# Cross-attention prologue with K of two batches first, fills moved, and a new layout of the maxima steps over the tile slots

### What does this kernel compute?

```python
def _L0_xattn_ref(query, key, value, mask, Wq, bq, Wk, bk, Wv, bv, Wo, bo):   # key = value = ctx_1024
    q = _split_heads(query @ Wq.T + bq)
    k = _split_heads(key @ Wk.T + bk)
    v = _split_heads(value @ Wv.T + bv)
    scores = jnp.einsum('bhqd,bhkd->bhqk', q, k) / math.sqrt(DH)
    scores = jnp.where(mask[:, None, :, :], scores, jnp.float32(1e-09))
    attn = jax.nn.softmax(scores, axis=-1)
    x = jnp.einsum('bhqk,bhkd->bhqd', attn, v)
    x = x.transpose(0, 2, 1, 3).reshape(query.shape[0], -1, H * DH)
    return x @ Wo.T + bo
...
x = x + _L0_xattn_ref(_layernorm(x, axis=-1), ctx_1024, ctx_1024, mask, ...)
x = x + _L0_attn_ref(_layernorm(x, axis=-1), ...)
x = x + _L0_ffn_ref(_layernorm(x, axis=-1), ...)
```

### What was edited?

In the prologue all four K chunks of batch 0 are projected ahead of the query transposes, each into a bank of its own, and K of batch 1 is projected, split, written and read ahead of the loop. The fill of key tile 0 moves ahead of the normalisation's GpSimd steps; that of key tile 1 becomes a ScalarE copy at the start; `qc` is filled in two parts, the second inside the loop after K of batch 2; the fills of `qe` and `mzero` move to the other branch. The mask check is cut into four pieces on VectorE and four on ScalarE that stand between the query groups. The second part of the queries is stored before the branch and loaded at position 14, the late weights at position 40. In the loop the maxima steps are laid out differently, the output "o" moves from offset 24 to 25 (slot 11 to 12), and where the maxima row "m" is due the maxima steps are issued before it.

```diff
@@ -72,9 +72,9 @@
         self.stats, self.mv = sb("stats", [P, NT, 6], F32), sb("mv", [P, NT, 2], F32)
         self.eps_t, self.expo, self.rstd = sb("eps_t", [P, NT], F32), sb("expo", [P, NT], F32), sb("rstd", [P, NT], F32)
         self.rest = sb("rest", [P, 512], F32)
-        self.q_parts = room["q_parts"]
-        self.fmin, self.fsum = sb("fmin", [P, 1], F32), sb("fsum", [P, 1], F32)
-        self.ok_a, self.ok = sb("ok_a", [P, 1], F32), sb("ok", [P, 1], F32)
+        self.q_first, self.q_rest = room["q_first"], room["q_rest"]
+        self.fmin, self.fsum = sb("fmin", [P, 4], F32), sb("fsum", [P, 4], F32)
+        self.ok_a, self.ok_b, self.ok = sb("ok_a", [P, 4], F32), sb("ok_b", [P, 4], F32), sb("ok", [P, 1], F32)
         self.x_in = [sem("x_in0"), sem("x_in1")]
         self.w_in, self.mask_in = sem("w_in"), sem("mask_in")
...
@@ -108,9 +109,9 @@
         sp.wait_ge(self.split, 4 if first else 16)
         for s, part in enumerate(Q_OF_SLOT):
             sp.dma_start(self.room["q_scr"][s, :, :, :, lo:hi].rearrange("a r p n -> (a r p) n"),
-                         self.q_parts[:, part, lo:hi]).then_inc(self.q_stored[0 if first else 1], 16)
-
-    def gpsimd(self, pool):
+                         self.q_first[:, part, :] if first else self.q_rest[:, part, lo:hi]).then_inc(self.q_stored[0 if first else 1], 16)
+
+    def gpsimd(self, pool, meanwhile):
         nc = self.nc
         pool.memset(self.keep["ones_f"][:, :], 1.0).then_inc(self.cst, 1)
         pool.memset(self.eps_t[:, :], EPS).then_inc(self.cst, 1)
@@ -118,6 +119,7 @@
         pool.wait_ge(self.cst, 3)
         for n, (t0, t1) in enumerate(((0, 4), (4, NT))):
+            meanwhile(n)
             pool.wait_ge(self.var_done, t1)
             nc.gpsimd.tensor_tensor(self.rstd[:, t0:t1], self.mv[:, t0:t1, 1], self.eps_t[:, t0:t1], ALU.add)\
                 .then_inc(self.cst, 1)
@@ -143,52 +145,60 @@
                 nc.vector.tensor_scalar(xn[:, t * D:(t + 1) * D], x_sb[:, t, :], self.mv[:, t, 0:1],
                                         self.rstd[:, t:t + 1], ALU.subtract, ALU.mult).then_inc(self.xn_done, 1)
-        qf, parts, rest = self.room["qf"], self.q_parts, self.rest
+        qf, rest = self.room["qf"], self.rest
         for g in range(4):
             s = slice(512 * g, 512 * g + 512)
+            at = lambda part: self.q_rest[:, part, s] if g else self.q_first[:, part, :]
             dve.wait_ge(self.q_evac, g + 1)
-            nc.vector.tensor_copy(parts[:, 0, s], qf[:, s]).then_inc(self.split, 1)
+            nc.vector.tensor_copy(at(0), qf[:, s]).then_inc(self.split, 1)
             dve.wait_ge(self.split, 4 * g + 1)
-            nc.vector.tensor_tensor(rest[:, :], qf[:, s], parts[:, 0, s], ALU.subtract).then_inc(self.split, 1)
+            nc.vector.tensor_tensor(rest[:, :], qf[:, s], at(0), ALU.subtract).then_inc(self.split, 1)
             dve.wait_ge(self.split, 4 * g + 2)
-            nc.vector.tensor_copy(parts[:, 1, s], rest[:, :]).then_inc(self.split, 1)
+            nc.vector.tensor_copy(at(1), rest[:, :]).then_inc(self.split, 1)
             dve.wait_ge(self.split, 4 * g + 3)
-            nc.vector.tensor_tensor(parts[:, 2, s], rest[:, :], parts[:, 1, s], ALU.subtract).then_inc(self.split, 1)
+            nc.vector.tensor_tensor(at(2), rest[:, :], at(1), ALU.subtract).then_inc(self.split, 1)
+            if g == 0:
+                dve.wait_ge(self.mask_in, 16)
+            nc.vector.tensor_reduce(self.fmin[:, g:g + 1], self.room["mask"][:, g * self.piece:(g + 1) * self.piece],
+                                    AX.X, ALU.min).then_inc(self.fmin_done, 1)
     def check_mask(self, dve):
         nc = self.nc
-        dve.wait_ge(self.mask_in, 16)
-        nc.vector.tensor_reduce(self.fmin[:, :], self.room["mask"][:, 0:self.half], AX.X, ALU.min)\
-            .then_inc(self.fmin_done, 1)
-
-        dve.wait_ge(self.fmin_done, 1)
-        dve.wait_ge(self.fsum_done, 1)
+        dve.wait_ge(self.fmin_done, 4)
+        dve.wait_ge(self.fsum_done, 4)
         nc.vector.tensor_scalar(self.ok_a[:, :], self.fmin[:, :], 257.0, None, ALU.is_equal).then_inc(self.ok_done, 1)
         dve.wait_ge(self.ok_done, 1)
-        nc.vector.scalar_tensor_tensor(out=self.ok[:, :], in0=self.fsum[:, :], scalar=257.0 * (self.n16 - self.half),
+        nc.vector.scalar_tensor_tensor(out=self.ok_b[:, :], in0=self.fsum[:, :], scalar=257.0 * self.piece,
                                        in1=self.ok_a[:, :], op0=ALU.is_equal, op1=ALU.mult).then_inc(self.ok_done, 1)
+        dve.wait_ge(self.ok_done, 2)
+        nc.vector.tensor_reduce(self.ok[:, :], self.ok_b[:, :], AX.X, ALU.min).then_inc(self.ok_done, 1)
+
+    def read_flag(self, dve):
+        nc = self.nc
         dve.wait_ge(self.okm_done, 1)
         nc.vector.tensor_scalar(self.keep["flag_i"][:, :], self.room["ps_f"][0:1, 0:1], float(P), None, ALU.is_equal)\
             .then_inc(self.flag_done, 1)
-    def scalar(self, act):
+    def scalar(self, act, g):
         nc, ps_t, ps_q = self.nc, self.room["ps_t"], self.room["ps_q"]
-        act.wait_ge(self.bqs_done, 1)
-        for g in range(4):
-            act.wait_ge(self.tr_done, g + 1)
-            nc.scalar.activation(self.room["xnT"][:, 512 * g:512 * g + 512], ps_t[g % 2], ACT.Copy)\
-                .then_inc(self.tr_evac, 1)
-            act.wait_ge(self.q_done, g + 1)
-            nc.scalar.activation(self.room["qf"][:, 512 * g:512 * g + 512], ps_q[g % 2], ACT.Identity,
-                                 bias=self.bqs[:, 0:1], scale=DH ** -0.5).then_inc(self.q_evac, 1)
-
-    def sum_mask(self, act):
+        if g == 0:
+            act.wait_ge(self.bqs_done, 1)
+        act.wait_ge(self.tr_done, g + 1)
+        nc.scalar.activation(self.room["xnT"][:, 512 * g:512 * g + 512], ps_t[g % 2], ACT.Copy)\
+            .then_inc(self.tr_evac, 1)
+        act.wait_ge(self.q_done, g + 1)
+        nc.scalar.activation(self.room["qf"][:, 512 * g:512 * g + 512], ps_q[g % 2], ACT.Identity,
+                             bias=self.bqs[:, 0:1], scale=DH ** -0.5).then_inc(self.q_evac, 1)
+
+    def sum_mask(self, act, g):
         nc = self.nc
-        act.wait_ge(self.mask_in, 16)
-
-        words = self.room["mask"][:, self.half:self.n16]
-        nc.scalar.activation(words.bitcast(BF16), words, ACT.Copy, accum_out=self.fsum[:, :]).then_inc(self.fsum_done, 1)
+        if g == 0:
+            act.wait_ge(self.mask_in, 16)
+
+        words = self.room["mask"][:, self.half + g * self.piece:self.half + (g + 1) * self.piece]
+        nc.scalar.activation(words.bitcast(BF16), words, ACT.Copy, accum_out=self.fsum[:, g:g + 1])\
+            .then_inc(self.fsum_done, 1)
     def tensor(self, pe):
         nc, ps_t, ps_q, xn = self.nc, self.room["ps_t"], self.room["ps_q"], self.room["xn"]
...
@@ -220,15 +230,16 @@
 MISC = {-39: ("k", 0), -35: ("k", 1), -33: ("k", 2), -31: ("k", 3), -21: ("v", 0), -16: ("v", 1), -11: ("v", 2),
-        -10: ("v", 3), -4: ("m", 0), 24: ("o", 0)}
-MAX_AT = {-17: (0, 1), -15: (2, 3), -14: (4,), -13: (5,), -12: (6, 7), -10: (8, 9), -9: (10,), -8: (11, 12),
-          -7: (13, 14), -6: (15,)}
+        -10: ("v", 3), -4: ("m", 0), 25: ("o", 0)}
+MAX_AT = {-17: (0, 1), -15: (2, 3), -14: (4,), -13: (5,), -12: (6, 7), -11: (8,), -10: (9, 10), -9: (11,),
+          -8: (12,), -7: (13,), -6: (14, 15)}
 SPLIT_M = -5
 LOADS = {-48: "ctx", -28: "k_write", -26: "k_read", -4: "m_rows"}
 FIRST = -26
 TILES = NB * KT
-LAST = TILES + 12
-PRIMED = (("k", 0), ("k", 1), ("k", 2), ("k", 3), ("v", 0), ("v", 1))
+LAST = TILES + 13
+PRIMED = (("k", 0, 0), ("k", 0, 1), ("k", 0, 2), ("k", 0, 3), ("v", 0, 0), ("v", 0, 1),
+          ("k", 1, 0), ("k", 1, 1), ("k", 1, 2), ("k", 1, 3))
 def batch_at(pos, off):
...
@@ -280,7 +291,10 @@
         kst = [k[:, :].rearrange("r (a n) -> r a n", a=NPAIR) for k in kst_flat]
         qc = sb("qc", [P, NPAIR, TOK], BF16)
         qe = sb("qe", [P, NPAIR, SQ], BF16)
-        v = [sb(f"v{i}", [P, KT, NPAIR, VW], F32) for i in range(2)]
+        VN = KT * NPAIR * VW
+        v_flat = sb("v", [P, 2 * VN], F32)
+        v = [v_flat[:, i * VN:(i + 1) * VN].rearrange("k (t p c) -> k t p c", p=NPAIR, c=VW) for i in range(2)]
+        two_ones = sb("two_ones", [P, 1], F32)
         probs4 = sb("probs", [P, NPR * NPAIR * P], F32)
         probs = [probs4[:, i * NPAIR * P:(i + 1) * NPAIR * P] for i in range(NPR)]
         mx2 = sb("mx2", [P, 4, NPAIR], F32)
@@ -295,7 +309,7 @@
         args2 = kst_flat[1][:, 0:4096].bitcast(F32)
         fill, arg = (args2[:, i * NPAIR * P:(i + 1) * NPAIR * P] for i in range(2))
-        q_parts = kst_flat[1][:, 4096:4096 + 3 * TOK].rearrange("p (s n) -> p s n", s=3)
+        q_first = v_flat[:, 0:768].bitcast(BF16).rearrange("p (s n) -> p s n", s=3)
         mask_q = kst_flat[2][:, 0:802].bitcast(U8)[:, 0:SK]
         mask_k = kst_flat[2][:, 1024:1024 + KT * SQ // 2].bitcast(U8).rearrange("p (t q) -> p t q", q=SQ)
```

(133 more changed lines are left out.)

### Where does the old version spend its time?

The page is one execution under the profiler, slowest core; times in us unless marked ns, Lnnn a source line. Parts: engine busy times, 40 slices in busy tenths (PEclk is TensorE's granted clock), DMA queues, the critical chain, the costliest instruction groups (busy, mean ns, idle before and its releaser), DMA issues. The chain is left out here.

```text
span 1263.6 us, 41424 instructions
## 1 busy us (share of the span) xinstructions
PE 1101.9 (87%) x18314; PEld 701.5 (56%) x18314; DVE 821.3 (65%) x1431; ACT 637.0 (50%) x767; POOL 525.4 (42%) x631
## 2 busy tenths in 40 slices
PE   2515999999999999999999999998674789999996
PEld 1203555555556555555655555555453657777775
DVE  7625778878787878777877878788168871111115
ACT  1301666666666666666666666665634133333331
POOL 6265556455545555554555455560078120000001
PEclk7656999999999999999999999999977879999999
DMA  6465565565556655665565566552010000000001
GB/s 223 143 206 193 167 193 170 187 186 171 186 183 199 192 178 182 180 189 184 174 186 182 185 190 191 164 162 74 4 35 0 1 1 17 18 17 17 17 17 33
DMA packets 62865, 164.24 MB, mean 130 GB/s; under 512 B 7904, under 2 KB 18784, under 8 KB 62560
## 3 DMA queue, kind: packets, MB, share of 16 engines
q1 hardware_dynamic: 62688, 161.64, 40.9%
HBM read 117.88 MB, written 43.54 MB: 128 GB/s over the span
## 5 line engine op out<-in xcount | busy, mean ns | idle before, releaser
L605 DVE TENSOR_REDUCE mx<-maxps 128x2 f32<-128x802 f32 (+1 forms) x512 | 485.9, 987 | 114.4 <-PE maxps L753 110.5
L571 ACT ACTIVATE probs<-score 128x1024 f32<-128x1024 f32 (+1 forms) x416 | 425.8, 1024 | 242.2 <-PE score L771 239.6
L788 PE MATMUL pvps<-probs,v 128*17 128x128 f32 x6656 | 263.6, 275 | 2.1 <-issue 1.3
L490 POOL CAST kparts<-kf 128x400 bf16<-128x400 f32 (+1 forms) x128 | 67.1, 524 | 341.5 <-ACT kf L544 285.7
L771 PEld LDWEIGHTS score<-qc,kst 64*128 64x128 bf16 x6656 | 123.1, 96 | 134.5 <-ACT probs L571 83.3
L771 PE MATMUL score<-qc,kst 64*128 64x64 bf16 x6656 | 171.4, 192 | 27.4 <-ACT probs L571 27.2
L753 PE MATMUL maxps<-kst,qc 64*64 64x401 bf16 (+1 forms) x2048 | 162.2, 355 | 14.5 <-DMA kst<-k_scr 7.7
L788 PEld LDWEIGHTS pvps<-probs,v 128*17 128x17 f32 x6656 | 146.4, 96 | 24.0 <-issue 3.2
L731 PE MATMUL misc<-ctxT,wk 128*128 128x400 f32 (+1 forms) x252 | 125.5, 581 | 32.3 <-ACT kf L544 19.8
L1403 DVE SCALAR_TENSOR_TENSOR acc<-ps_dn,swe,acc 128x128 f32<-128x128 f32 x128 | 36.0, 344 | 171.9 <-PE ps_dn L1441 154.3
L1337 ACT ACTIVATE hT<-ps_up 128x512 f32<-128x512 f32 x128 | 76.0, 598 | 139.1 <-PE ps_up L1452 139.0
(11 more groups left out here) (159 smaller groups left out, 699.0 us busy)
## 6 DMA issues: line engine op xcount, KB each, us to landing
kst<-k_scr SPq DMA_DIRECT2D x192, 400.2 KB, 4.2
k_scr<-kparts SPq DMA_DIRECT2D x32, 1200.8 KB, 4.9
ctxT<-in_ctxT SPq DMA_DIRECT2D x32, 800.5 KB, 7.0
kst<-in_mask SPq DMA_DIRECT2D x1, 3202.0 KB, 13.5
q_scr<-kst SPq DMA_DIRECT2D x6, 384.0 KB, 4.5
qc<-q_scr SPq DMA_DIRECT2D x6, 384.0 KB, 6.7
wup<-in_w_up SPq DMA_DIRECT2D x8, 256.0 KB, 2.7
wdn<-in_w_dn SPq DMA_DIRECT2D x8, 256.0 KB, 3.1
```

The source lines that it names most:

```text
L571: nc.scalar.activation(probs[tile % NPR][0:n, :], score[0:n, :, :].rearrange("k a c -> k (a c)"), ACT.Exp).then_inc(exp_done, 1)
L605: nc.vector.tensor_reduce(mx2[:, chunk, 2 * quad:2 * quad + 2], maxps[s % 2][:, :, 0:MCH[chunk][1]], AX.X, ALU.max).then_inc(max_red, 1)
L788: last = nc.tensor.matmul(pvps[32 * g:32 * g + VW, r * P:(r + 1) * P], v[p][0:n, t, pair, :], moving[:, pair, :, :], start=(t == 0 and r = ...
```

### How long did it take before?

| | before |
|---|---|
| median of 3 runs | 1267.99 us (1264.76 to 1268.93) |
| the profiled execution's own time | 1265.53 us |
| its span in the trace | 1263.6 us |
| TensorE busy | 1101.9 us (87%) |
| VectorE busy | 821.3 us (65%) |
| ScalarE busy | 637.0 us (50%) |
| GpSimd busy | 525.4 us (42%) |
| one reduction of maxima (L605 DVE TENSOR_REDUCE), mean, count | 987 ns, 512 |
| one exponential (L571 ACT ACTIVATE), mean, count | 1024 ns, 416 |
| TensorE busy from 256 to 384 us | 123.88 of 128 us |
| TensorE busy from 60 to 80 us | 5.18 of 20 us |

### What was predicted before the run?

Until the first score matmul at 124.23 us the engines mostly wait; the loop then takes about 24.8 us a batch. 1268 - 36 (opening) + 3 (loop, +0.1 us a batch) = 1235 us, later stages nothing; range 1219 to 1249.

### Faster or slower?

New time over old: 0.9851, so faster.

| | before | after |
|---|---|---|
| median (4 runs each) | 1266.74 us (1264.76 to 1268.93) | 1249.95 us (1246.06 to 1252.66) |
| ratio to before, 95% interval | | 0.9851 (0.9819 to 0.9883) |
| the profiled execution's own time, its span | 1265.53, 1263.6 us | 1249.49, 1247.5 us |
| first exponential of the loop starts | 124.88 us | 89.72 us |
| last exponential of the loop starts | 911.93 us | 896.33 us |

The median before now counts a fourth run; the first three had given the 1267.99 us from which the forecast was summed. The kernel is about 17 us faster, against the 33 us of the forecast; 1249.95 us lies just past the upper end of the stated range. The opening ends 35.2 us earlier, the loop takes 19.6 us longer, and the later blocks take the same time.

What follows compares the result with a forecast made beforehand.

Steps and rivals of the forecast that it cites:

- The opening: Before the loop: reordered fills and early K of both batches bring the first score to near 88 us, 36 us earlier.
- The wait of K chunk 0 for the output: In the loop: output a tile later, behind one more 0.99 us reduction, makes K chunk 0 wait some 0.7 us more.
- The maxima slots and the maxima row: In the loop: one maximum less beside a K chunk removes 0.57 us, maxima ahead of the row hide 0.15; together some 0.6.

### Why was the forecast right on the opening and too low on the loop?

**What caused the measured outcome.** The new prologue starts the loop 35 us earlier, and 19.6 us of that are lost again inside the loop, which passes 32 batches of 13 tiles each. The larger part of the loss is the new layout of the loop: it lengthens each batch from 24.83 to 25.34 us. With the old layout put back, and nothing else changed, the kernel took 1237.47 us instead of 1249.95 (0.9759 and 0.9851 of the kernel before, each on its own chip); with the new layout alone on the old prologue it took 1282.2 us against 1268.79 for the kernel before on the same chip. Within the layout the cause is the output's move to tile 12, behind one more reduction and directly ahead of K chunk 0: put back alone, it gives 1237.48 us, the same as putting everything back. That loss was foreseen, almost to its size; the gain that was to pay for it did not come.

**The opening (right, 36 us forecast, 35.2 measured; in part by luck).** The forecast had the normalisation done at 24 us, the first K write at 35, its use at 54 and the first score at 88; the trace has 23.7, 35.6, 55.6 and 89.1. The second write was forecast at 55 us and came at 60.3: ScalarE and GpSimd had to wait for K of batch 1, whose projections began at 44.4 us because TensorE sat behind a V copy that VectorE made only after four query groups with a mask piece each. Its keys were used at 82.8 instead of 75. This did not show in the sum, because the forecast had also let the maxima of batch 0 run to 81 us, and they were done by 77.6; the two errors cancelled.

**The wait of K chunk 0 for the output (right in kind, somewhat low).** The forecast said that one more reduction would stand between the transposed output and its normalisation and that K chunk 0, which needs the same bank, would wait 0.7 us more. TensorE's idle time there went from none to 0.77 us, and slot 0 grew by 0.84. With 0.20 given back in slot 11, where the transpose had been, the move costs 0.63 us a batch.

**The maxima slots and the maxima row (wrong; the step that failed).** The forecast booked some 0.6 us of gain a batch here: 0.57 for one maxima step less beside K chunk 2, whose wait on VectorE should go, and 0.15 for maxima issued ahead of the maxima row (the two add up to 0.72, not 0.6). It put the cost of the steps' new places at nothing. The slot of K chunk 2 did shrink, by 0.41 us, and that of slot 5 by 0.17, but not by that wait: in the trace after, the weights of the step behind K chunk 2 still stand 0.57 us idle, as they do behind every K chunk, while TensorE runs the chunk's second matmul. What went was the second step with its own wait for a reduction. What was left out is, first, the tile that gained a step, slot 2, which grew by 0.3 us, and above all the end of the chain. The last tile with maxima steps now holds two of them instead of one; the final reduction starts 0.81 us after K chunk 3 instead of 0.10, the four small VectorE steps behind it come as much later, and the matmuls of the maxima row wait 0.70 us for the last of them. With the new maxima slots as the only change in the loop, slot 9 went from 1.68 to 2.30 us and the period from 24.82 to 25.17. The new order hides 0.31 of that in slot 9 and 0.15 in slot 10, but with both the pair is still 0.15 us longer than before (1.99 + 1.84 against 1.69 + 1.99), where I had booked 0.15 us less. Slots and order together gain 0.11 us a batch, not 0.6. So the layout cost 0.51 us a batch, where 0.1 was booked: 16 us in 31 periods instead of 3.

**The loads moved into the loop (left out of the sum).** I had booked nothing for the second part of the queries being loaded at position 14, that is among the tiles of batch 1. Six loads of 384 KB went out from 127.68 us, the write of a batch's keys (1200.8 KB) issued at 136.80 had its reads follow only at 147.01, and the scores of batch 2 started 3.88 us late, waiting for a row of 6 KB issued at 135.31 us behind those loads. After the idle time TensorE ran slower for a few tiles: its two matmuls of a K chunk at 145.19 us took 1.70 us, against 0.94 elsewhere in the loop, and the granted clock had a mean of 0.66 of full speed from 144 to 152 us, against 1.00 from 128 to 136 and from 152 to 160. With the old layout and the new prologue the first five batches still took 130.3 us against 125.0, so this is about 5 us. Issued nine positions later, the same loads left the first two batches at their steady length and stalled the loop for 8.65 us at another place, and the kernel took 1253.81 us. The Trainium skill, page "DMA: Bandwidth & Descriptors", section "Queues, rings and completion order", says that each DMA engine consumes the descriptors of a ring in ring order; the trace agrees, in that a row of 6 KB issued behind the loads was used 8.36 us after its issue (143.67 - 135.31), with TensorE waiting for it, and that with the loads issued behind the row that wait was gone.

**The total.** From the spans: 1263.6 - 35.2 + 15.8 (31 periods of 0.51 us more) + 5.3 (the first batches) = 1249.5, against 1247.5 measured. The 2 us left lie in single long batches: over batches 5 to 28 the kernel before takes 2.8 us more than 24 of its median periods, the kernel after nothing. In time the layout cost less than the 16 us of its longer period: 12.5 us with the new prologue (1249.95 - 1237.47), where the kernel with the old layout takes 5.0 us more than its median periods over the same batches, and 13.4 us with the old prologue (1282.2 - 1268.79), where the reason for the difference stays open. The range given, up to 1249 us, was too narrow at the top by a microsecond, since an error of half a microsecond a batch is worth 16 us here and nothing in the forecast checked the maxima chain to its end.

### What carries over to other kernels?

In a loop that goes round many times, follow each moved piece to whoever needs its bank or its result next, in the order in which the finishing engine gets to it: a tile that becomes shorter here can be paid for where that chain ends. Where a new opening and a new loop layout come together, time them apart, since here one hid part of the other: the opening alone was worth 31 us, the layout alone cost 13. And a large load that leaves the opening for the loop is not free there if small transfers on the path share its queue; look for a place with slack behind it, and if the transfers of every batch already follow each other closely there may be none.

### What did the runs show of the hardware?

VectorE instructions that run beside GpSimd ones are held up very unevenly. The normalisations of both kernels, by count and durations in ns (min/median/max), before and after:

```profile
L143 DVE TENSOR_SCALAR probs<-x_sb,mv,rstd x16: 334/786/12387, 11.3 to 33.4; 128x128 f32<-128x128 f32 x16
```

```profile
L145 DVE TENSOR_SCALAR probs<-x_sb,mv,rstd x16: 331/807/1110, 11.2 to 22.7; 128x128 f32<-128x128 f32 x16
```

Before, one normalisation of 128x128 values lasted 12.39 us, from 13.92 to 26.31 us, while GpSimd ran two fills back to back, one of 6.92 us and one of 5.54 us, from 13.83 to 26.23 us; the shortest took 0.33 us. After, beside GpSimd's arithmetic, none lasted over 1.11 us. The statistics instructions on VectorE were not slowed by a fill: four took 0.88 us beside a GpSimd fill of 5.54 us in the kernel after and 0.87 us without one before. The Trainium skill, page "GPSIMD Engine Reference", section "1. Specifications", says that GpSimd shares its SBUF interfaces with VectorE and that they contend when the VectorE instruction runs in a two-port mode or reads two SBUF inputs; the trace agrees that some kinds of VectorE instruction suffer and others do not, and no run here shows in which mode an instruction ran. The length of the one that hung through both fills I had not expected. That moving the fills away is what halved this stretch, from 19.83 to 9.64 us, is read from the two traces; no run moved the fills alone.
